# Attention stage of a one-core transformer layer: K and Q projected once per batch and restacked through DRAM

## The chip, the cores and the metric

One NeuronCore of a Trainium2 chip runs the whole layer in one launch. The metric is the device time of one execution in microseconds (us), lower is better. Engines: PE (TensorE), DVE (VectorE), ACT (ScalarE), POOL (GpSimd) and SP (SyncE, which here only issues DMAs). Each works through its own instruction list in order and waits on semaphores for the others.

## The reference

A pre-norm attention layer followed by a mixture-of-experts layer, all fp32; B = 8, S = 512, D = 128, 16 heads of 8, E = 8 experts with F = 512, two experts per token.

```python
xn = layernorm(x)
Q, K, V = (xn @ W.T + b).reshape(B, S, 16, 8).transpose(0, 2, 1, 3)   # W, b of each
scores = einsum('bhqd,bhkd->bhqk', Q, K) / sqrt(8)
out = einsum('bhqk,bhkd->bhqd', softmax(scores), V)
x = x + out.transpose(0, 2, 1, 3).reshape(B, S, D) @ Wo.T + bo
t = layernorm(x)                       # router: top 2 of 8 experts, softmax of the two logits
t2 = sum over the 2 experts of gate * (relu(t @ W1[e].T + b1[e]) @ W2[e].T + b2[e])
x = x + layernorm(t + t2) * gamma + beta
```

## The kernel before

**Two stages.** `attention` does both layer norms, attention, router and the sending of each token's row to its two experts' regions in DRAM (`sent`). `experts` loads lots of 256 rows, runs the two matmuls of an expert, scatters the results to DRAM (`results`) and at last adds and normalises them.

**Beats.** Attention is one software pipeline in steps called beats. A beat T scores one group: a query tile of 128 rows for a quad, that is 4 heads (g = 0 to 3). 4 tiles make a quad, 4 quads (16 beats, `GROUPS`) a batch, 8 batches 128 beats. In beat T:

- PE `scores` writes q x k for beat T into one of three banks (`s_psum`), and DVE `maxima` takes the negated row maximum out of each (`mneg`).
- A row maximum must be subtracted before the exponential. It becomes a row of the operand: each head has 32 partitions of `qs` and `ks`, 3 x 8 for the high and low halves of its 8 numbers and one, `SHIFT_ROW`, for the maximum against a 1. After a quad's four beats `turn` transposes `mneg` on PE (4 transposes) and DVE adds the bank to `qs`.
- PE `scores_t` writes the transposed scores of the group `ST_LAG` = 5 beats earlier into one of `ST_BANKS` = 2 banks; ACT takes the exponential into `pt`.
- PE `values` multiplies the group of `PV_LAG` = 7 beats earlier with V: 4 fp32 matmuls on 4 column groups, 8 records of the trace. One beat of PE is, in order: s0 st0 s1 st1 s2, turn, side, st2 s3 st3, values.

**Side tasks.** One task at most per beat runs in a bank of its own (`side_psum`), each waiting for the one before to be taken out. K and Q are projected once per quad (two tasks): 3 fp32r matmuls with weights already stacked as high/low (`wh`, `wl`), then ACT writes the high half masked (`hm`), DVE the stacked result. V comes twice per batch, XT and OT (transposes, split into high on ACT and low on DVE), O and X2T once. `turn_psum` is a second such bank for the maxima, for turning P x V and for the router's small matmuls.

**Order.** First 48 beats and last 41 are written out, the 80 between are five turns of a register loop of 16 beats, with waits against register values. Expert weights (`expert_weights`) are transposed in beats -8 to 3.

**Experts.** Per lot of 256 rows and for each half h: DVE `res` (result times gate, after `rows_stored[h]` says that this half's last scatter has landed), POOL `goal_now` (the destination indices, L1154), POOL `fence` L1159, POOL indirect DMA L1160. Relu of the four parts of `hid`: three on ACT (L1210), one on DVE (L1252).

Of the kernel before, what the change touches and what calls it, by code (L numbers as in the profile page):

```python
# [26 lines left out]
ds = bass.ds  # L27
# [24 lines left out]
SCORE_ROWS = 3 * HD  # L52
SHIFT_ROW = SCORE_ROWS
ST_LAG = 5
PV_LAG = 7
FIRST_BEAT = -11
LAST_BEAT = GROUPS * (B - 1) + 46
LOOP_FROM = 37
LOOPS = 5
SIDES = 14  # L60
HIGHS = 10
PLACE_STEPS = 1 + TILES + 5
S_BANKS = 3
ST_BANKS = 2
PT_SLOTS = 4


def s_bank(k):

    k %= 4 * GROUPS  # L70
    return 1 if k == 4 * GROUPS - 1 else k % S_BANKS


def s_bank_last_user(k):

    j = k - 1
    while s_bank(j) != s_bank(k):
        j -= 1
    return j


def side_task(T):

    if T % 8 == 0:
        kind, of, n = "V", T // 8, QUADS * B // 2
    elif T % 4 == 2:
        kind, of, n = "K", (T + 6) // 4, QUADS * B
    elif T % 4 == 3:
        kind, of, n = "Q", (T + 5) // 4, QUADS * B
    elif T % GROUPS == 9:  # L90
        kind, of, n = "XT", (T + 7) // GROUPS, B
    elif T % GROUPS == 13:
        kind, of, n = "OT", (T - 29) // GROUPS, B
    elif T % GROUPS == 1:
        kind, of, n = "O", (T - 33) // GROUPS, B
    elif T % GROUPS == 5:
        kind, of, n = "X2T", (T - 37) // GROUPS, B
    else:
        return None
    return (kind, of) if 0 <= of < n else None  # L100
# [3 lines left out]
for _T in range(FIRST_BEAT, LAST_BEAT + 1):  # L104
    if side_task(_T):
        SIDE[side_task(_T)] = len(SIDE)


class Beat:


    def __init__(self, T, turn=0):
        self.T, self.turn = T, turn

    def scores(self):
        return self.T if 0 <= self.T < GROUPS * B else None

    def st(self):
        n = self.T - ST_LAG
        return n if 0 <= n < GROUPS * B else None  # L120

    def pv(self):
        n = self.T - PV_LAG
        return n if 0 <= n < GROUPS * B else None

    def tiles(self, b, j=0, count=TILES):

        at = TILES * b + j
        return slice(at, at + count) if isinstance(self.turn, int) else ds(self.turn * TILES + at, count)

    def every(self, period, offset, count):

        n, r = divmod(self.T - offset, period)
        return n if r == 0 and 0 <= n < count else None

    def wait(self, eng, sem, count, per_batch):

        if isinstance(self.turn, int):
            if count > 0:
                eng.wait_ge(sem, count)  # L140
        else:
            eng.wait_ge(sem, self.turn * per_batch + count)


def expert_weights(t):

    if not isinstance(t.turn, int):
        return ()
    if -E <= t.T < 0:
        return (t.T + E,)  # L150
    if 0 <= t.T < E // 2:
        return (E + 2 * t.T, E + 2 * t.T + 1)
    return ()


def beats(eng, body):

    for T in range(FIRST_BEAT, LOOP_FROM):
        body(Beat(T))
    with eng.Fori(0, LOOPS) as turn:  # L160
        for T in range(LOOP_FROM, LOOP_FROM + GROUPS):
            body(Beat(T, turn))
    for T in range(LOOP_FROM + GROUPS * LOOPS, LAST_BEAT + 1):
        body(Beat(T))
# [31 lines left out]
class Kept:  # L196
# [7 lines left out]
    def count_turns(self, name, eng, table_ready):  # L204
# [3 lines left out]
                            for e in range(E)]  # L208


def attention(nc, x, Wq, bq, Wk, bk, Wv, bv, Wo, bo, Wr, br, W1, b1, W2, beta, kept, sent):
# [1152 lines left out]
```

## Time and profile before

| | us |
|---|---|
| median of 3 runs | 820.38 (817.01 to 851.0) |
| profiled execution | 810.76, of which span 809.0 |
| busy: PE / DVE / ACT / POOL | 671.2 / 568.6 / 464.1 / 266.7 |

The span is the time between the first and the last instruction of the profile. Busy PE time is modelled, because matmuls are pipelined, and says little of how full PE is; what ended an engine's idle time, and how long the same point of two periods are apart, say more.

### The profile page before, as it was taken

To read this page: it belongs to the slowest core of one execution; us is meant where nothing else is said; L and a number is where in the kernel's file an instruction comes from. 1 tells how busy PE (TensorE), PEld (TensorE's weight loads), DVE (VectorE), ACT (ScalarE), POOL (GpSimd) and SP (SyncE) were. 2 spreads that over 40 slices of the span, in tenths; PEclk is the share of its full clock that TensorE was granted. 3 is DMA by queue.
4 is the path that set the end of the run, shared out by engine and by line. 5 is a ranking of instruction groups with operands and counts; after the bars stand their busy time and mean duration, and the time that the engine had idled before them with its cause. 6 is when DMAs were issued, how large, how long until landed. Compare 5 with 4: busy or idle time off the path is not lost. (4 is left out here: it accounts for less than half of the span.)

```text
span 809.0 us, 15512 instructions
## 1 busy us (share of the span) xinstructions
PE 671.2 (83%) x4154; PEld 395.9 (49%) x4154; DVE 568.6 (70%) x1415; ACT 464.1 (57%) x922; POOL 266.7 (33%) x534
## 2 busy tenths in 40 slices
PE   5899999999999999999999999995119898889300
PEld 4654344444445445455445444333119888888300
DVE  4486579999999999999899998922104455455483
ACT  2345468778778778778778777761103333333142
POOL 4001000002133223222222131224535666666485
PEclk9995589999999999999999999986558999999855
DMA  7300000000000000000000000000041222212352
GB/s 240 90 0 1 0 1 1 1 1 2 1 29 0 3 23 0 3 23 0 3 23 0 3 23 1 10 18 18 17 117 50 62 62 63 63 53 60 105 161 78
DMA packets 36747, 28.54 MB, mean 35 GB/s; under 512 B 3761, under 2 KB 32480, under 8 KB 36714
## 3 DMA queue, kind: packets, MB, share of 16 engines
q1 hardware_dynamic: 30922, 18.48, 8.2%
q0 software_dynamic: 4416, 8.53, 3.0%
q10 hardware_dynamic: 1376, 1.13, 0.5%
q8 instruction: 15, 0.25, 0.1%
q14 instruction: 18, 0.15, 0.1%
HBM read 16.43 MB, written 12.22 MB: 35 GB/s over the span
## 5 line engine op out<-in xcount | busy, mean ns | idle before, releaser
L669 DVE TENSOR_REDUCE mneg<-s_psum 128x1 f32<-128x512 f32 x512 | 326.6, 682 | 56.6 <-PE s_psum L873 54.0
L530 ACT ACTIVATE pt<-st_psum 128x512 f32<-128x512 f32 x512 | 278.7, 598 | 103.2 <-PE st_psum L888 99.5
L888 PE MATMUL st_psum<-qs,ks 32*128 32x512 f32 x512 | 166.9, 449 | 7.7 <-ACT pt L530 6.1
L873 PE MATMUL s_psum<-ks,qs 32*128 32x512 f32 x512 | 161.5, 525 | 3.0 <-DVE w1l L753 1.5
L983 PE MATMUL pv_psum<-pt,vst 128*32 128x512 f32 x1024 | 146.6, 647 | 0.0
L873 PEld LDWEIGHTS s_psum<-ks,qs 32*128 32x128 f32 x512 | 66.9, 192 | 120.8 <-DVE mneg L669 90.4
L888 PEld LDWEIGHTS st_psum<-qs,ks 32*128 32x128 f32 x512 | 76.8, 193 | 59.5 <-ACT pt L530 46.6
L1210 ACT ACTIVATE hid<-h_psum,b1c 128x256 f32<-128x256 f32 x108 | 43.6, 472 | 88.1 <-PE h_psum L1328 88.1
L1337 PE MATMUL y_psum<-w2t,hid 128*128 128x128 f32 x576 | 80.6, 284 | 14.4 <-DVE hid L1252 14.3
L1160 POOL DMA_INDIRECT results<-res,goal_now x72 | 71.5, 994 | 38.8 <-issue 38.8
L1337 PEld LDWEIGHTS y_psum<-w2t,hid 128*128 128x128 f32 x576 | 71.1, 195 | 20.9 <-DVE hid L1252 20.9
L489 POOL DMA_INDIRECT sent<-xrow,placeu x64 | 62.3, 974 | 18.4 <-issue 18.4
L1263 DVE TENSOR_SCALAR res<-ysum,goals 128x128 f32<-128x128 f32 x72 | 25.5, 355 | 57.7 <-DMA results<-res,goal_now 50.2
L540 ACT ACTIVATE hm<-side_psum,bmask,bcol 128x512 fp32r<-128x512 f32 x64 | 49.9, 780 | 26.3 <-PE side_psum L837 23.8
L378 POOL TENSOR_TENSOR vareps<-moments,eps 128x4 f32<-128x4 f32 x8 | 1.6, 202 | 145.0 <-DVE moments L615 145.0
L1326 PE MATMUL h_psum<-xh,w1h 128*128 128x256 f32 x144 | 44.1, 307 | 1.2 <-DVE xl L1235 1.2
L983 PEld LDWEIGHTS pv_psum<-pt,vst 128*32 128x32 f32 x1024 | 20.6, 110 | 42.7 <-issue 42.7
L1328 PE MATMUL h_psum<-xh,w1l 128*128 128x256 f32 x144 | 41.1, 285 | 0.0
L1327 PE MATMUL h_psum<-xl,w1h 128*128 128x256 f32 x144 | 41.0, 285 | 0.0
L460 POOL TENSOR_TENSOR vareps<-moments,eps 128x4 f32<-128x4 f32 x8 | 1.6, 199 | 112.8 <-DVE moments L767 112.8
L835 PE MATMUL side_psum<-xth,wh 128*128 128x512 f32 x64 | 34.5, 539 | 2.1 <-DVE ks L715 1.6
L1314 PE MATMUL x_psum<-ident,lot 128*128 128x128 f32 x74 | 14.8, 282 | 24.5 <-DMA lot<-sent 24.5
(192 smaller groups left out, 1008.6 us busy)
## 6 DMA issues: line engine op xcount, KB each, us to landing
lot<-sent SPq DMA_DIRECT2D x37, 132.0 KB
got<-results SPq DMA_DIRECT2D x16, 256.0 KB, 3.3
xres<-in_L_attn_x_dram SPq DMA_DIRECT2D x8, 256.0 KB, 6.9
pt<-in_L_ffn_W_dram SPq DMA_DIRECT2D x1, 2048.0 KB, 14.4
out_dram<-got SPq DMA_DIRECT2D x8, 256.0 KB, 2.3
results<-res,goal_now POOLq DMA_INDIRECT x72
sent<-xrow,placeu POOLq DMA_INDIRECT x64
sent<-tail ACTq DMA_DIRECT2D x4, 132.0 KB, 3.9
```

The source lines that it names most:

```text
L489: nc.gpsimd.indirect_dma_start(out=sent, out_offset=bass.IndirectOffsetOnAxis(ap=placeu[:, j, k:k + 1], axis=0), in_=xrow[:, k, j, :], in_ ...
L530: nc.scalar.activation(pt[:, n % PT_SLOTS, g, :], st_psum[:, k % ST_BANKS, :], ACT.Exp, scale=SCALE).then_inc(exp_done, 1)
L540: nc.scalar.activation(hm[:], side_psum[:, 0, :], ACT.Identity, bias=bmask[:, QUADS * w + c:QUADS * w + c + 1], scale=bcol[:, col:col + 1] ...
L669: nc.vector.tensor_reduce(mneg[:, (n // 4) % 2, n % 4, 32 * g + SHIFT_ROW:32 * g + SHIFT_ROW + 1], s_psum[:, s_bank(k), :], AX_X, ALU.max, ...
L873: mm(s_psum[:, s_bank(k), :], qs[r, q % QUADS, P * (n % 4):P * (n % 4) + P], ks[r, q % QUADS, :], start=True, stop=True).then_inc(s_made, 1)
L888: mm(st_psum[:, k % ST_BANKS, :], ks[r, q % QUADS, P * (n % 4):P * (n % 4) + P], qs[r, q % QUADS, :], start=True, stop=True).then_inc(st_m ...
L983: ins = mm(pv_psum[32 * g:32 * g + 32, 0, :], vst[:, n % 4, 4 * (q % QUADS) + g, :], pt[:, n % PT_SLOTS, g, :], start=(n % 4 == 0), stop=( ...
L1160: nc.gpsimd.indirect_dma_start(out=results, out_offset=bass.IndirectOffsetOnAxis(ap=goal_now[:, h:h + 1], axis=0), in_=res[:, h, :], in_of ...
L1210: nc.scalar.activation(hid[:, f, :], h_psum[:, f, 0:SLOTS], ACT.Relu, bias=b1c[:, FC * e + f:FC * e + f + 1]).then_inc(relu_act, 1)
L1326: mm(dst, w1h[:, k, :], xh[:], start=True, stop=False)
L1328: mm(dst, w1l[:, k, :], xh[:], start=False, stop=True).then_inc(h_made, 1)
L1337: ins = mm(y_psum[:, h, 0:D], hid[:, f, P * h:P * h + P], w2t[:, FC * e + f, :], start=(f == 0), stop=(f == FC - 1))
```

## The change

**K and Q.** Projected once per batch, unstacked, by one fp32 matmul each of 512 columns. ACT writes the high part, DVE the low part. SP stores both (`store_parts`, 2 x 256 KB) to a DRAM tensor `parts` and loads them back (`load_parts`) head by head into the stacked layout of `ks` and `qs`, which now hold two batches: 12 loads of 64 KB for K, 12 for Q and one that clears the shift rows.
**Shift.** `mneg` is packed to 16 columns; one transpose, an ACT copy of 16 x 128, and 4 small DMAs (4 rows of 512 bytes each) write the shift rows of `qs`. DVE has no part in it.
**V, XT, OT, O.** Plain fp32: no halves; V once per batch, copied by ACT; its bias is folded into `bo`.
**Order.** `turn_psum` is gone, all side tasks use one bank; `ST_BANKS` is 3, `ST_LAG` 6, `PV_LAG` 8, the first beat -18, the last 39 after the last batch's start (was 46). All beats are written out. Expert weights are loaded after K and Q of batch 0 and transposed in beats 2 to 5.
**Experts.** All relus on ACT; `goal_now` is written by DVE in front of `res`.

```diff
-ST_LAG = 5
-PV_LAG = 7
-FIRST_BEAT = -11
-LAST_BEAT = GROUPS * (B - 1) + 46
+ST_LAG = 6
+PV_LAG = 8
+FIRST_BEAT = -18
+LAST_BEAT = GROUPS * (B - 1) + 39
-ST_BANKS = 2
+ST_BANKS = 3
+def early_tasks(T):
+    if (q := per_quad(T, 4)) is not None:
+        yield "SHIFT", q
+    if (q := per_quad(T, 13)) is not None:
+        yield "TURN", q
+    for kind, offset in (("XT", -14), ("K", -13), ("Q", -10), ("V", -2), ("OT", 26), ("O", 27), ("X2T", 31)):
+        if (b := once(T, offset)) is not None:
+            yield kind, b
+def late_tasks(T):
+    for kind, offset in (("LOGITS", 32), ("COUNTS", 36)):
...
+            def store_parts(w, b):
+                sp.wait_ge(side_done, SIDE["KQ"[w], b] + 1)
...
+                sp.dma_start(parts[b % 2, w, 0], high[:, w, :].bitcast(F32)).then_inc(parts_stored[w], 16)
+                sp.dma_start(parts[b % 2, w, 1], low[:, w, :].bitcast(F32)).then_inc(parts_stored[w], 16)
+            def load_parts(w, b):
+                z = b % 2
+                sp.wait_ge(parts_stored[w], 32 * (b + 1))
...
+                for r, part in enumerate(((0, 0, 1), (0, 1, 0))[w]):
+                    for g in range(4):
+                        at = 32 * g + HD * r
+                        sp.dma_start(dst[at:at + HD, z].bitcast(F32), by_head[z, w, g, part]).then_inc(kq_in[z], 16)
...
+            def beat(T):  # SP
+                if (q := per_quad(T, 4)) is not None:
+                    z, c = (q // QUADS) % 2, q % QUADS
+                    sp.wait_ge(side_done, SIDE["SHIFT", q] + 1)
...
+                    for j in range(TILES):
+                        sp.dma_start(qs[SHIFT_ROW:P:32, z, c, P * j:P * j + P].bitcast(F32),
+                                     shift_rows[4 * j:4 * j + 4, q % 2, :].bitcast(F32)).then_inc(shift_in, 16)
+                if (b := once(T, -13)) is not None:
+                    store_parts(0, b)
+                if (b := once(T, -10)) is not None:
+                    load_parts(0, b)
+                    store_parts(1, b)
+                if (b := once(T, -8)) is not None:
+                    load_parts(1, b)
+                if T == -8:                                # then x of batch 1, W1, W2, b1, x of the others
...
+            def scores_t(T, g):  # PE
+                if n % 4 == 0 and g == 0:
+                    pe.wait_ge(shift_in, 16 * TILES * (q + 1))
+                if k >= ST_BANKS:
+                    pe.wait_ge(exp_done, k - ST_BANKS + 1)
...
+            def beat(T):         # PE
+                scores(T, 0)
+                scores_t(T, 0)
+                scores(T, 1)
+                scores_t(T, 1)
+                for kind, of in early_tasks(T):
+                    side(kind, of)
+                scores(T, 2)
+                scores_t(T, 2)
+                scores(T, 3)
+                scores_t(T, 3)
+                values(T)
+                for kind, of in late_tasks(T):
+                    side(kind, of)
...
-                        pool.wait_ge(rows_stored[h], stored_count(u))
-                        pool.wait_ge(goals_taken, u + 2)
-                        nc.gpsimd.tensor_tensor(goal_now[:, h:h + 1], goals[:, u & (GOALS - 1), h, 0:1],
-                                                zero2[:, 0:1], ALU.add).then_inc(goals_now, 1)
-                        pool.wait_ge(goals_now, u * HALVES + h + 1)
-                        pool.wait_ge(y_done, u * HALVES + h + 1)
-                        nc.gpsimd.tensor_tensor(fence2[:], zero2[:], zero2[:], ALU.add)
+                        pool.wait_ge(y_done, (u * HALVES + h + 1) * 2)
+                        nc.gpsimd.tensor_tensor(fence2[:], zero4[:, 0:1], zero4[:, 0:1], ALU.add).then_inc(fenced, 1)
...
-                    for f in range(FC - 1):
+                    for f in range(FC):
...
+                        dve.wait_ge(fenced, u * HALVES + h + 1)
+                        nc.vector.tensor_copy(goal_now[:, h:h + 1], goals[:, u & (GOALS - 1), h, 0:1])\
+                            .then_inc(y_done, 1)
```

ACT takes a side task's bank after the third exponential of its beat, DVE after its fourth maximum; the copies out of LOGITS and COUNTS stand on DVE between the second and third maximum of the next beat.

## Rows read from the trace of the kernel before

**Rows 1.** One tile: every maximum (shortest/median/longest ns, first and last start)
```profile
L669 DVE TENSOR_REDUCE mneg<-s_psum x512: 652/680/693, 34.7 to 526.6; 128x1 f32<-128x512 f32 x171
```
**Rows 2.** Windows: stretch, its us, busy us of each engine, granted clock, DMA
```profile
58.00:62.00 4.00, 4.00 (x12) 2.22 (x11) 3.47 (x9) 2.36 (x5) 0.00 (x0) 0.50 0.01 2
...
80.00:100.00 20.00, 19.32 (x73) 6.61 (x65) 11.24 (x18) 9.47 (x18) 0.00 (x0) 0.50 0.00 0
100.00:104.00 4.00, 4.00 (x16) 1.15 (x16) 1.60 (x4) 1.40 (x3) 0.00 (x0) 0.50 0.02 4
...
150.00:250.00 100.00, 98.48 (x625) 47.33 (x617) 93.47 (x201) 78.83 (x151) 19.66 (x38) 1.00 0.02 7
```
**Rows 3.** Timeline of DVE, shift add, same beat of two batches (start, us)
```profile
245.01 0.68 DVE L691 TENSOR_TENSOR qs<-turn_psum,qs 128x512 fp32r<-128x512 f32 x1
...
304.97 0.68 DVE L691 TENSOR_TENSOR qs<-turn_psum,qs 128x512 fp32r<-128x512 f32 x1
```
**Rows 4.** Timeline of PE: P x V, first and last of seven late beats; half clock
```profile
503.20 1.06 PE L983 MATMUL pv_psum<-pt,vst 128*32 128x512 f32 x8
...
523.16 1.06 PE L983 MATMUL pv_psum<-pt,vst 128*32 128x512 f32 x8
...
539.47 1.94 PE L983 MATMUL pv_psum<-pt,vst 128*32 128x512 f32 x8
```
**Rows 5.** Timeline of DVE and ACT inside such a late beat (idle before, releaser)
```profile
514.71 1.29 DVE L669 TENSOR_REDUCE mneg<-s_psum 128x1 f32<-128x512 f32 x2 [0.39 <-PE s_psum L873]
...
514.94 2.27 ACT L530 ACTIVATE pt<-st_psum 128x512 f32<-128x512 f32 x4 [1.06 <-PE st_psum L888]
```
**Rows 6.** Groups of instructions by line and shape: busy us, mean ns, idle before
```profile
L540 ACT ACTIVATE hm<-side_psum,bmask,bcol 128x512 fp32r<-128x512 f32 x64 | 49.9, 780 | 26.3 <-PE side_psum L837 23.8
...
L715 DVE SCALAR_TENSOR_TENSOR qs<-side_psum,bcol,hm 128x512 fp32r<-128x512 f32 x32 | 23.7, 742 | 3.9 <-ACT hm L540 3.9
...
L691 DVE TENSOR_TENSOR qs<-turn_psum,qs 128x512 fp32r<-128x512 f32 x32 | 21.8, 681 | 2.0 <-PE turn_psum L904 1.9
...
L729 DVE TENSOR_TENSOR vst<-side_psum,bvb 128x256 f32<-128x256 f32 x16 | 6.6, 414 | 0.0
...
L722 DVE TENSOR_TENSOR xtl<-side_psum,xth 128x512 fp32r<-128x512 f32 x8 | 5.4, 680 | 0.1
```
**Rows 7.** Timeline of the start: SP's time to issue, and the first normalisation
```profile
2.80 0.43 SPq L354 DMA_DIRECT2D xn<-in_L_attn_Wo_dram  x1
...
3.66 0.22 SPq L356 DMA_DIRECT2D xn<-in_L_attn_bq_dram  x1
...
8.85 1.70 ACT L565 ACTIVATE xn<-xres,shift,rstd 128x128 f32<-128x128 f32 x4
...
13.30 9.08 SPq L364 DMA_DIRECT2D xres<-in_L_attn_x_dram  x7
```
**Rows 8.** DMA issues: size, us from issue to landing
```profile
xn<-in_L_attn_Wk_dram SPq DMA_DIRECT2D x1, 64.0 KB, 2.4
```
**Rows 9.** Timeline after the last beats: second normalisation of the last batch
```profile
561.56 0.38 DVE L767 BATCH_NORM_AGGREGATE moments<-stats 128x2 f32<-128x6 f32 x4
...
569.06 0.21 POOL L460 TENSOR_TENSOR vareps<-moments,eps 128x4 f32<-128x4 f32 x1
```
**Rows 10.** Timeline of one lot of the expert stage
```profile
663.45 0.99 POOL L1160 DMA_INDIRECT results<-res,goal_now  x1 [0.53 <-issue]
...
665.93 0.29 DVE L1263 TENSOR_SCALAR res<-ysum,goals 128x128 f32<-128x128 f32 x1 [1.26 <-DMA results<-res,goal_now]
...
666.48 0.20 POOL L1154 TENSOR_TENSOR goal_now<-goals,zero 128x1 uint32<-128x1 uint32 x1
666.77 0.19 POOL L1159 TENSOR_TENSOR fence<-zero 128x2 uint32<-128x2 uint32 x1
...
666.98 1.38 PE L1337 MATMUL y_psum<-w2t,hid 128*128 128x128 f32 x10 [0.31 <-DVE hid L1252]
...
667.49 0.99 POOL L1160 DMA_INDIRECT results<-res,goal_now  x1 [0.53 <-issue]
```

More of the change, by code:

```diff
@@ L103 @@
+def late_tasks(T):
+    for kind, offset in (("LOGITS", 32), ("COUNTS", 36)):
+        if (b := once(T, offset)) is not None:
+            yield kind, b
 SIDE = {}
 for _T in range(FIRST_BEAT, LAST_BEAT + 1):
[L105 to L142, printed above, removed]
@@ L145, in expert_weights @@
[L145 to L164, printed above, removed]
+    for _task in (*early_tasks(_T), *late_tasks(_T)):
+        SIDE[_task] = len(SIDE)
@@ L367, in _ @@
+            for T in range(FIRST_BEAT, LAST_BEAT + 1):
+                beat(T)
             sp.wait_ge(later_loaded, 16)
@@ L524, in beat @@
+            def beat(T):
+                if (q := per_quad(T, 12)) is not None:
+                    act.wait_ge(pv_made, 4 * q + 4)
+                    if q >= 1:
+                        act.wait_ge(side_made, SIDE["TURN", q - 1] + 1)
+                    nc.scalar.copy(pvs[:], pv_psum[:, 0, :]).then_inc(pv_copied, 1)
+                n = st_of(T)
                 for g in range(4):
@@ L553, in beat_and_gates @@
-            def beat_and_gates(t):
-                if t.T == -8:
-                    act.wait_ge(cols_ready, 1)
-                beat(t)
-                if (b := t.every(GROUPS, 41, B)) is not None:
-                    t.wait(act, gap_done, b + 1, 1)
-                    nc.scalar.activation(gexp[:], gap[:], ACT.Exp).then_inc(gexp_done, 1)
-                if (b := t.every(GROUPS, -9, B)) is not None:
-                    t.wait(act, shift_done, b + 1, 1)
+                    if g == 1 and (b := once(T, 35)) is not None:
+                        act.wait_ge(gap_done, b + 1)
+                        nc.scalar.activation(gexp[:], gap[:], ACT.Exp).then_inc(gexp_done, 1)
@@ L764, in route @@
                     ins.then_inc(stats2_done, 1)
-                if t.every(GROUPS, 35, B) is not None:
+                if once(T, 29) is not None:
                     for j in range(TILES):
@@ L853, in _, with columns @@
[L853 to L861 removed]
+            pe.wait_ge(w_ready, 1)
+            def columns():
+                pe.wait_ge(b_loaded, 96)
+                pe.wait_ge(consts_ready, 1)
+                pe.wait_ge(bvb_ready, 1)
+                mm(st_psum[:, 0, 384:384 + E], ones[:], brrow[:], start=True, stop=True)
+                nc.tensor.transpose(st_psum[:, 0, 400:400 + E], wrraw, ident[0:E, 0:E])
+                mm(st_psum[:, 0, 256:384], bvb, wt[:, 3, :], start=True, stop=False)
+                mm(st_psum[:, 0, 256:384], ones[:], borow, start=False, stop=True).then_inc(cols_made, 1)
@@ L1009, in beat @@
                     ins.then_inc(turned, 1)
-                if t.T == 2:
-                    pe.wait_ge(b1_loaded, 16)
-                    nc.tensor.transpose(turn_psum[:, 0, 0:E * FC], b1raw, ident[0:E * FC, 0:E * FC])\
-                        .then_inc(b1_turned, 1)
-            beats(pe, beat)
+            for T in range(FIRST_BEAT, LAST_BEAT + 1):
+                beat(T)
             kept.count_turns("tensor", pe, table_ready)
```

787 lines of the change are left out of this document (333 added, 454 removed).

## The prediction

> **What bounds the kernel now.** I read first where the maxima begin and end, which gives the length of the scoring part: 34.7 to 526.6 us, 491.9 us for 128 beats [rows 1]. Then the busy time by windows: in a steady 100 us DVE is busy 93.47 us and ACT 78.83 us; from about 58 to 104 us the granted clock is 0.50 of full, that is the level of 1.2 GHz, with PE busy throughout, and DVE works only 11.24 of 20 us there [rows 2]. The same beat of two neighbouring batches is 59.96 us apart, 3.75 us a beat [rows 3]. So over a batch DVE works 0.935 x 60 = 56.0 us, ACT 0.788 x 60 = 47.3 us.
>
> DVE isn't the whole story. Near the end, where no K or Q is projected any more, beats stay 3.33 us apart (seven in a row, 503.20 to 523.16) [rows 4], although DVE and ACT both stand idle in them, 0.39 and 1.06 us [rows 5]. That is a ring through PE and ACT: with two banks the last transposed score of a beat needs the second exponential, behind it PE is taken for 1.06 us by P x V, and only then comes the first transposed score of the next beat, with two more exponentials until the ring closes. It is a floor under each beat in which DVE has little to do.
>
> **The change, steady part, per batch.** Durations are means of [rows 6] where no other group is named.
>
> DVE loses: K and Q, 8 instructions of 0.742 become 2, 6 x 0.742 = 4.45; the shift adds, 4 x 0.681 = 2.72; V, 2 x 0.414 = 0.83; the low halves of XT and OT, 2 x 0.680 = 1.36. Sum 9.36. Neighbouring records overlap by some 0.07 us each, which takes about 1 us back: 56.0 - 8.4 = 47.6 us stay.
> ACT loses 6 of 8 `hm` of 0.780, 4.68, and gains one V copy (nearest row: an exponential of the same size, 2.27 / 4 = 0.57 [rows 5]) and four 16 x 128 copies for the shift, between 0.1 and 0.6 each; I take 0.25, since few rows are read: 47.3 - 4.68 + 0.6 + 1.0 = 44.2 us.
> The ring: a third bank asks for the first exponential instead of the second, 2.27 / 4 = 0.57 us less [rows 5]: 3.33 - 0.57 = 2.76, x 16 = 44.2 us.
> PE's new single matmuls of 512 fp32 columns aren't in the trace. Such a one costs no more than the four column groups of P x V together, 1.06 us at full clock and 1.94 at half [rows 4], and more than nothing; I take the upper end. They are four (K, Q, V, O alike) in place of 24 + 24 + 12 short ones, and lie beside DVE's backlog of up to three banks.
>
> So three limits lie within 3.4 us of one another, where before one stood alone. The pitch will not be the largest of them. Before, it was 60.0 - 56.0 = 4.0 us above DVE's work, and I keep 4.0. Two new losses come on top. In the beats 14, 15 and 0 of a batch ACT has bunched work: 12 exponentials of 0.57, two normalisations of 1.70 [rows 7], five passes over 128 x 512 (V, X2T, two copies, pvs) of some 0.57 and a shift copy, 13.3 us against DVE's 12 maxima of about 0.64 [rows 5] and some statistics, 9 us. A lead of three banks hides 1.7, and part of the rest replaces losses already counted: +2. And the router's two reads share the side bank: PE may not turn P x V until DVE has read logits (counts) between its second and third maximum, and then DVE has no score left to work on while PE turns. That is about 0.7 us twice, +1.4. Pitch 47.6 + 4.0 + 2 + 1.4 = 55.0 us, 3.44 a beat.
>
> The shift's own path must fit in the beats between SHIFT and the first transposed score that needs it, two beats, 6.9 us, less the transpose's place in its beat, about 1. ACT copies after its third exponential (behind pvs, some 2.7 us into the beat), SP issues four DMAs of 0.22 to 0.43 us [rows 7], the last lands up to 2.4 us after its issue [rows 8]: 2.7 + 0.25 + 4 x 0.25 + 2.4 + hops 0.2 = 6.5 us after the beat's start, against 6.9. It is hidden, with 0.4 us to spare. Queued behind a late SHIFT on PE are all further scores of both kinds, so DVE and ACT too would run dry once their banks are empty, about 1 to 2 us later.
>
> SP per batch issues 4 stores, 25 loads and 16 shift DMAs. At 0.43 us, the row for 64 KB, the 12 loads of K take 5.2 us, less than the two beats (6.9) before the next SHIFT on SP. DMA engines were 2% busy [rows 2]. All this I cost at nothing; uncovered it is the second and third rival.
>
> By the Trainium skill ("DMA: Bandwidth & Descriptors", Rules for kernel authors, "Use all 16 engines") a DMA whose outermost dimension is 8, as these loads have, runs on at most 8 of the 16 engines. No row here shows such a transfer. Were the 2.4 us of the whole 64 KB load all transfer and doubled, each of the two loads in the starting chain would be late by at most 2.4 us, and the sum would be 761 instead of 756; in the steady part it would stay hidden.
>
> The 128 beats: 122 of them are taken at the new pitch, 122/16 x (60.0 - 55.0) = -38 us. The first six hold the expert weights now: 8 DVE instructions of 0.68 us and a wait for W1 in beat 2, while the old beats 0 to 3 had the W2 half of it: +2. The stretch at half clock [rows 2] stays as it is in my sum. Bounds: without it, DVE at 11.24 per 20 us instead of 93.5% loses 8 us per 20, so -16; twice as long, +16.
>
> **Start.** Old first score 34.7. New chain: normalised rows at 10.6 [rows 7] (DVE's blank of `qs` first, +0.3); transposes and copy 1.9; K matmul 1.9; high and low 0.78 + 0.74; store, 0.9 of issue and 2.4 to landing; 12 loads 5.2; Q's store 0.9 + 2.4; 13 loads 5.6 and 2.4 to landing: 36.0. The Q matmul hides behind K's loads. +1.5 us; bounds -1 (issue at 0.22) and +8.
>
> **Tail.** DVE had the last batch's moments at 561.94, but POOL took them at 569.06 because it was still sending the batch before [rows 9]. Sends now start 7 beats earlier in relation to the scores and end before: -7.1. One low half (0.68) and a third of O's short matmuls go too: -2. The lag grows by one beat, made good by shorter beats: 0. What is late next is the last batch's own send, unchanged. Sum -9, bounds -2 and -14.
>
> **Experts.** The ring today is POOL: indirect 0.99, `goal_now` 0.20, fence 0.19, issue gap 0.53, hops 0.1, makes 2.02 a half, 4.04 a lot [rows 10]. Without `goal_now` POOL alone would need 3.5. Then the latency rules: from the indirect DMA's start 2.48 us to DVE (663.45 to 665.93), a copy in front of `res` 0.1 to 0.2, `res` 0.29, hop 0.1, fence 0.19, 0.53 of issue: about 3.76. PE waits for DVE's part of `hid` today (0.31) [rows 10]; on ACT, which isn't held up by landings, it comes sooner. 36 lots x 0.28 = -10 us. Bounds: -20 (POOL's limit) and +7 (copy paid, nothing gained).
>
> **Sum** against the profiled span: 809 - 38 + 2 + 1.5 - 9 - 10 = 755.5, say 756. The profile itself took 810.76, the median of the runs shown is 820.38, 1.014 times the span, so the forecast for the median is 756 x 1.014 = 766 us.
>
> **Rivals.**
> 1. *The shift arrives late.* PE waits at each quad's first transposed score. For: only 0.4 us of slack by my own sum, and the DMAs are SBUF to SBUF, which no row shows. Against: banks and ACT's spare time absorb part. With 1.0 us lost per quad, 32 in all, 788 us of span, median 799.
> 2. *SP is the bottleneck* (the other side). The only row with many DMAs in sequence shows 9.08 / 7 = 1.3 us each [rows 7]. At that price K's 12 loads take 15.6 us, the SHIFT behind them on SP is 8.7 us late, and Q's 13 loads (17 us) reach past the next SHIFT too, by about 3: some 11 us per batch, x 7.5 = +82, less about 12 that banks absorb, so 826, median 838. By the same count it makes the kernel slower than before from about 1.1 us per issue on; below 0.57 it costs nothing. Against: those seven stood behind 4 MB of weights, with 4 times the bytes each.
> 3. *Better balance.* No half-clock stretch, and bunches of ACT absorbed: pitch 53 (-15) and -16: 725, median 735.
> 4. *The ring stays.* If the third bank doesn't loosen it and beats stay at 3.33 at least, heavier ones above, pitch 57: +15, 771, median 782.
>
> **Chances.** Forecast 0.50, late shift 0.14, SP 0.07, better balance 0.12, ring 0.17. The likeliest one's own range, from start, tail, experts and half the clock term, is 745 to 787. The range that should hold 8 in 10 takes in rivals 3 and 1: 730 to 805. A measurement can tell about 2%, that is 804 and 837 against 820.38. Faster takes all but the upper part of the late shift and SP: 0.86; within 2%: 0.08 (late shift above 804, SP milder); slower: 0.06.
>
> **What would show it.** Right: the last maximum near 490 us; the same beat of two batches 55 us apart; DVE's idle time spread in small pieces; `st_psum` matmuls not waiting for `qs` DMAs; 3.76 us between every second indirect scatter. Wrong: long PE waits before L888's successor released by a DMA (rival 1), SP's issues in unbroken rows across SHIFT (rival 2), beats of exactly 3.33 us (rival 4), first score after 44 us. The weakest step is the assumption that losses of 4 us carry over when three limits lie side by side.

## Result: 1.24 times the time of before, and the profile after

| | before | after |
|---|---|---|
| median, us | 817.59 (10 runs, 800.6 to 851.0) | 1010.21 (10 runs, 990.81 to 1020.39) |
| ratio | | 1.2385, interval 1.2249 to 1.252 |
| profiled span | 809.0 | 995.2 |
| first score to last maximum [rows 1] | 34.7 to 526.6 = 491.9 | 53.1 to 719.5 = 666.4 |
| last maximum to first scatter of results | 85.3 | 81.2 |
| first to last scatter | 147.5 | 144.0 |
| after the last scatter | 49.6 | 50.5 |

The forecast was 766 us (range 730 to 805). Some runs of either kernel are a few per cent longer at a lower granted clock; here and below, ratios and their intervals go by the others.

The 186.2 us between the two spans are 18.4 at the start, 174.5 in the scoring part, -4.1 in the tail, -3.5 in the experts and 0.9 at the end. The page of the kernel after (engines' busy time; granted clock in 40 slices of the span, 9 is full, 5 is half) and the row of its maxima:

```profile
span 995.2 us, 13292 instructions
...
PE 821.8 (83%) x3718; PEld 398.3 (40%) x3718; DVE 500.5 (50%) x1321; ACT 452.0 (45%) x943; POOL 255.9 (26%) x461
...
PEclk9996555555555555555555575556957599999955
...
L634 DVE TENSOR_REDUCE mneg<-s_psum x512: 657/680/693, 53.1 to 719.5; 128x1 f32<-128x512 f32 x171
```

From the fourth slice on the clock row is 5 nearly throughout. The windows (stretch, its us, busy us of PE, PE's weight loads, DVE, ACT, POOL, granted clock, DMA share, GB/s) give its size:

```profile
60.00:100.00 40.00, 34.81 (x139) 19.54 (x139) 27.10 (x44) 20.95 (x39) 0.00 (x0) 0.72 0.55 130
...
150.00:250.00 100.00, 97.29 (x357) 36.62 (x358) 55.10 (x124) 49.70 (x100) 8.22 (x22) 0.50 0.17 34
...
450.00:550.00 100.00, 97.29 (x362) 37.07 (x361) 53.77 (x122) 49.12 (x98) 16.21 (x31) 0.50 0.19 37
```

Before stood at clock 1.00 in the same stretch, with DVE at 93.47 [rows 2]. Now TensorE works at its level of 1.2 GHz for over 400 us on end, is busy 97% of the time in the records, and DVE is nearly half idle. The waits over the whole span (engine, what it waited to make, who released it: us in total, times, longest) say the same:

```profile
ACT pt L541 <- PE st_psum L817: 300.7, 214, 3.7
DVE mneg L634 <- PE s_psum L801: 274.6, 201, 3.6
```

So does one beat on PE and DVE (start, duration, idle before and what ended it). P x V takes 1.94 us, the half-clock duration of [rows 4]:

```profile
303.70 1.29 DVE L634 TENSOR_REDUCE mneg<-s_psum 128x1 f32<-128x512 f32 x2 [0.18 <-PE s_psum L801]
304.13 1.94 PE L875 MATMUL pv_psum<-pt,vst 128*32 128x512 f32 x8
...
308.63 1.29 DVE L634 TENSOR_REDUCE mneg<-s_psum 128x1 f32<-128x512 f32 x2 [3.64 <-PE s_psum L801]
...
310.07 1.12 PE L831 MATMUL side_psum<-ident,pvs 128*128 128x128 f32 x4 [1.05 <-DVE logits L678]
```

The copy of the shift rows on ACT marks the quads; one batch of after is 394.28 - 304.62 = 89.66 us, against 59.96 [rows 3] and the 55.0 forecast:

```profile
304.62 0.24 ACT L507 CAST shift_rows<-side_psum 16x128 fp32r<-16x128 f32 x1
328.75 0.24 ACT L507 CAST shift_rows<-side_psum 16x128 fp32r<-16x128 f32 x1
351.51 0.24 ACT L507 CAST shift_rows<-side_psum 16x128 fp32r<-16x128 f32 x1
372.72 0.24 ACT L507 CAST shift_rows<-side_psum 16x128 fp32r<-16x128 f32 x1
394.28 0.24 ACT L507 CAST shift_rows<-side_psum 16x128 fp32r<-16x128 f32 x1
```

### The profile page after: what moved, and what is told of

The parts are those of the page before. It is cut to its first block and busy times, and to the rows that moved or that the text cites. A ratio compares the mean times of both kernels' runs of the same rounds, so it can differ in the third digit from the quotient of the medians.

```text
span 995.2 us, 13292 instructions
## 1 busy us (share of the span) xinstructions
PE 821.8 (83%) x3718; PEld 398.3 (40%) x3718; DVE 500.5 (50%) x1321; ACT 452.0 (45%) x943; POOL 255.9 (26%) x461
## 5 line engine op out<-in xcount | busy, mean ns | idle before, releaser
L541 ACT ACTIVATE pt<-st_psum 128x512 f32<-128x512 f32 x512 | 285.0, 596 | 301.3 <-PE st_psum L817 300.7
L875 PE MATMUL pv_psum<-pt,vst 128*32 128x512 f32 x1024 | 234.9, 1011 | 0.0
L801 PE MATMUL s_psum<-ks,qs 32*128 32x512 f32 x512 | 203.7, 753 | 36.9 <-DMA qs<-ks 26.6
L801 PEld LDWEIGHTS s_psum<-ks,qs 32*128 32x128 f32 x512 | 77.0, 270 | 267.0 <-DVE mneg L634 167.4
L817 PEld LDWEIGHTS st_psum<-qs,ks 32*128 32x128 f32 x512 | 88.1, 306 | 13.2 <-ACT pt L541 7.1
L1097 ACT ACTIVATE hid<-h_psum,b1c 128x256 f32<-128x256 f32 x144 | 56.9, 473 | 67.4 <-PE h_psum L1213 67.4
L1220 PE MATMUL y_psum<-w2t,hid 128*128 128x128 f32 x576 | 72.2, 280 | 0.0
L485 POOL DMA_INDIRECT sent<-xrow,placeu x64 | 62.3, 973 | 18.4 <-issue 18.4
L875 PEld LDWEIGHTS pv_psum<-pt,vst 128*32 128x32 f32 x1024 | 25.5, 137 | 75.5 <-issue 48.5
L831 PE MATMUL side_psum<-ident,pvs 128*128 128x128 f32 x128 | 34.3, 420 | 13.5 <-DVE counts L683 6.5
L1146 DVE COPY goal_now<-goals 128x1 uint32 x72 | 11.1, 154 | 60.1 <-DMA results<-res,goal_now 53.5
```

The source lines that it names most:

```text
L485: nc.gpsimd.indirect_dma_start(out=sent, out_offset=bass.IndirectOffsetOnAxis(ap=placeu[:, j, k:k + 1], axis=0), in_=xrow[:, k, j, :], in_ ...
L541: nc.scalar.activation(pt[:, n % PT_SLOTS, g, :], st_psum[:, k % ST_BANKS, :], ACT.Exp, scale=SCALE).then_inc(exp_done, 1)
L801: mm(s_psum[:, k % S_BANKS, :], qs[r, b % 2, c, P * (n % 4):P * (n % 4) + P], ks[r, b % 2, c, :], start=True, stop=True).then_inc(s_made, 1)
L817: mm(st_psum[:, k % ST_BANKS, :], ks[r, b % 2, c, P * (n % 4):P * (n % 4) + P], qs[r, b % 2, c, :], start=True, stop=True).then_inc(st_mad ...
L875: ins = mm(pv_psum[32 * g:32 * g + 32, 0, :], vst[:, b % 2, n % 4, 4 * (q % QUADS) + g, :], pt[:, n % PT_SLOTS, g, :], start=(n % 4 == 0), ...
L1097: nc.scalar.activation(hid[:, f, :], h_psum[:, f, 0:SLOTS], ACT.Relu, bias=b1c[:, FC * e + f:FC * e + f + 1]).then_inc(relu_act, 1)
```

## Experiments

**Theories on the clock.** A: the change took away the K and Q projections of each quad, six matmuls with operands on all 128 rows of TensorE's array; each matmul that is left in most beats works on 32 rows (scores) or writes 32 columns (P x V), and with those alone the clock isn't granted. (The two kinds were not tested apart.) B: it depends on the history, that is on the gap before the first score. C: the waits and the new order cost the time, the clock follows them.

### Putting work over 128 rows back, or taking it away

`fill6` is after plus six matmuls per quad whose result nobody reads:

```diff
+            def fill(T, first, last, beats, count):
+                if T % 4 not in beats or not first <= T < last:
+                    return
+                done = sum(1 for t in range(FIRST_BEAT, T) for _ in (*early_tasks(t), *late_tasks(t)))
+                pe.wait_ge(side_done, done)
+                for _ in range(count):
+                    mm(side_psum[:, 0, :], kept.w1h[:, 8, :], kept.w1h[:, 0:4, :].rearrange("p c d -> p (c d)"),
+                       start=True, stop=True)
...
+                fill(T, 6, 128, (2, 3), 3)      # PE's beat, ahead of the side tasks
```

> The changed kernel with work added to PE only: in each third and fourth beat of a quad three fp32r matmuls of 128 x 128 by 512 columns whose results nobody reads, in the place where the kernel before had its K and Q projections. Theory A (the clock stays at 1.2 GHz because the change took dense matmuls out of each quad): the granted clock comes back to 1.0 in the steady part, quads fall from 21.4 us to 13 to 15, the whole to about 790 to 820 us. Theory B (the clock was lost in the start and only its history matters) or C (the changed order of waits costs the time, whatever the clock): the six matmuls cost 6 x 0.43 us per quad at half clock, 32 quads, so about 80 us more than the changed kernel's 1010.

Measured: 923.73 us median, 1.148 of before (1.130 to 1.166). More work for PE, and 86 us less than after. A alone had expected a gain, but of another size: the 790 to 820 us and the steady 1.00 that it forecast were missed. PE's beat ahead of a fall of the clock, and windows behind it:

```profile
488.97 0.50 PE L817 MATMUL st_psum<-qs,ks 32*128 32x512 f32 x1 [0.97 <-ACT pt L541]
489.40 1.83 PE L875 MATMUL pv_psum<-pt,vst 128*32 128x512 f32 x8
```

```profile
490.00:510.00 20.00, 18.95 (x68) 8.62 (x60) 7.91 (x26) 8.01 (x17) 1.40 (x2) 0.50 0.01 2
511.00:517.00 6.00, 5.19 (x33) 2.00 (x33) 4.94 (x14) 4.30 (x9) 0.00 (x0) 0.99 0.23 88
517.00:527.00 10.00, 8.93 (x29) 3.42 (x25) 4.45 (x9) 3.26 (x6) 2.25 (x10) 0.50 0.27 40
```

The clock is up and down: in most batches it falls twice, near beat 0 for some 20 us and, after 7 us at full, for 10 more. Ahead of the first fall stands a wait of 0.97 us, ahead of the second none above 0.45. `fill6_early` is the same call with `fill(T, 6, 48, (2, 3), 3)`.

> The same added matmuls, but only in beats 6 to 47. Theory A: the clock is full while they are there and falls within a batch after they end; quads of 13 to 15 us up to beat 47 and about 21 after it, in all some 930 to 960 us. Theory B (history): once warm it stays warm, about 800 us. Theory C: no quad below 21 us.

975.21 us in a single run, 15 more than A's upper bound. Windows: the clock is mostly up while the added matmuls run and at half when they have ended. So a clock that was up doesn't stay up, which is what B says it does.

```profile
150.00:250.00 100.00, 93.85 (x515) 41.04 (x512) 72.06 (x159) 63.72 (x128) 16.35 (x31) 0.90 0.30 55
...
350.00:450.00 100.00, 96.24 (x361) 37.56 (x360) 53.67 (x124) 50.20 (x102) 18.83 (x34) 0.50 0.17 33
```

`warm_start` puts 14 unread matmuls into the gap before the first score and none later (`for _ in range(14): mm(side_psum[:, 0, :], wt[:, 0, :], xt[:], ...)` at T = -1).

> The changed kernel with 14 fp32 matmuls of 512 columns added only in the gap in which PE waits for the first K and Q (24 to 51 us), nothing added later. Theory B: the clock is up when scores begin and stays, 800 us or less. Theory A: it may be up for the first beats and is lost again, the steady part stays at 0.50 and 21.4 us a quad, total within 2% of 995 in the profile.

1017.3 us in a single run, last maximum 738.0: nothing gained. As a test of B it is weak, for it didn't bring a high clock to the first score. The added matmuls ended 11.70 us before it; the clock was 1.00 from 31 to 44 us and 0.50 from 45 to 52, and the first scores take 0.79 us each, the time of half clock:

```profile
25.36 14.87 PE L898 MATMUL side_psum<-xt,wt 128*128 128x512 f32 x28 [0.67 <-ACT vst L520]
51.93 0.79 PE L801 MATMUL s_psum<-ks,qs 32*128 32x512 f32 x3 [11.70 <-DMA qs<-ks]
```

What speaks against B is `fill6_early`, and after itself, which stood at 1.00 from 64 to 70 us and again from 81 to 87 and lost it both times. `fill6_thin` is `fill6` with both operands cut to `kept.w1h[0:32, ...]`.

> The kernel fill6 with the same six unread matmuls a group of four beats, of the same 512 columns and type, but from 32 rows (partitions 0 to 31) instead of 128. Theory A, as dense work: what kept the clock in fill6 was the work of all 128 rows, not the time that TensorE spends; then 32 rows don't keep it: granted clock 0.50 in 150 to 250, about 990 to 1030 us. Rival F (columns and busy time alone count): like fill6, clock 0.8 and 915 to 935 us.

1040.93 us in a single run. Two windows of it, and the whole scoring part of after, `fill6` and `fill6_thin`, in this order:

```profile
150.00:250.00 100.00, 98.95 (x357) 41.23 (x357) 51.87 (x117) 47.40 (x95) 5.98 (x12) 0.50 0.17 33
...
450.00:550.00 100.00, 92.70 (x421) 38.80 (x419) 60.04 (x135) 54.14 (x108) 25.39 (x49) 0.70 0.25 50
```

```profile
60.00:719.50 659.50, 633.35 (x2452) 245.38 (x2452) 377.98 (x832) 339.97 (x673) 100.71 (x193) 0.54 0.19 39
...
60.00:641.70 581.70, 542.56 (x2636) 235.69 (x2638) 374.89 (x831) 335.11 (x674) 100.64 (x193) 0.79 0.22 44
...
60.00:762.90 702.90, 676.16 (x2637) 291.73 (x2640) 378.98 (x832) 339.74 (x674) 100.66 (x193) 0.57 0.18 37
```

The same number of matmuls with the same columns gave 0.57 from 32 rows and 0.79 from 128 rows, where after has 0.54. The thin ones aren't wholly without effect: twice, from 455 to 500 and from 605 to 640 us, the clock was up in that run. But PE's busy time in the records isn't it; the rows at work matter. The Trainium skill ("TensorE: Matmul & The Clock Gate", Part 1) lets the gate follow how busy TensorE has lately been. Taken as the busy time of the records, the trace of after doesn't agree: 97.29 of 100 us busy, and 0.50; the measurement decides.

The opposite, on before: `before_one` leaves out two of the three products of each K and Q projection, those with the low halves, so that its K and Q are less exact.

```diff
-                    ins = split3(side_psum[:, 0, :], wh[:, w, c, :], wl[:, w, c, :], xth[:], xtl[:])
+                    ins = mm(side_psum[:, 0, :], wh[:, w, c, :], xth[:], start=True, stop=True)
```

> The kernel before, with only one of the three products of each K and Q projection (it leaves the products with the low halves out), so four fp32r matmuls fewer in each quad and nothing else changed. Theory A: the granted clock falls to 0.50 for large parts of the attention stage and the time rises, to 900 us and more. Theory B or C: no more than before, some us less than 818.

853.89 us in a single run, under the 900 that A had expected. Single runs of before reach 851 us, so that one run proves nothing; the same kernel again:

> The kernel before_one once more (before without the two products of each K and Q projection that hold a low half, so K and Q are less exact). Its single run took 853.89 us at a mean clock of 0.80, but single runs of before itself reach 851. Theory A: its runs lie at 835 to 860 us where before's lie at 805 to 820, ratio 1.03 to 1.05. Rival: that one run was disturbed, and the kernel takes 790 to 815 us, 0.97 to 1.00 of before, since it has less work.

879.79 us median, 4 runs from 848.87 to 917.81, beside 8 of before from 799.11 to 847.11. The lowest lies above before's highest, with less work to do; it is more than the 835 to 860 I expected, and the runs spread too widely for a ratio. A window of the first run:

```profile
150.00:250.00 100.00, 97.70 (x506) 43.96 (x507) 78.60 (x174) 66.23 (x126) 19.63 (x38) 0.76 0.02 6
```

Clock 0.76 where before had 1.00 [rows 2]. None of its falls in the steady part has a wait of PE above 0.81 us ahead of it, and this one, at 237 us, none above 0.44:

```profile
236.55 0.50 PE L873 MATMUL s_psum<-ks,qs 32*128 32x512 f32 x1 [0.44 <-DVE mneg L669]
```

```profile
238.00:270.00 32.00, 32.00 (x129) 14.41 (x123) 19.05 (x46) 17.50 (x35) 6.06 (x12) 0.50 0.00 0
```

This is the strongest support for A: a part of the change's saving, alone in the old kernel, makes it slower. It is a part only: one 128-row matmul per projection is still there for every quad, more than after has, which fits the smaller loss.

### What makes the clock fall, once there is enough of such work

`fill12`: `fill(T, 6, 128, (0, 1, 2, 3), 3)`, twice the unread work.

> The kernel after with three unread 128x128x512 matmuls in every beat from 6 to 127 (twelve a group of four beats, where the six of the kernel fill6 gave clock 0.80 and 924 us). Theory A: the more dense work, the more seldom the clock falls behind the ACT bunch at the end of a batch: clock 0.5 only for short stretches, attention clock above 0.9, 860 to 890 us. Rival E (the falls come from the waits of TensorE in the bunch, whatever it computes otherwise): the clock falls once a batch as with six, and at half clock the 3 x 0.43 us more a beat cost time: 930 to 960 us.

925.57 us median, 1.112 of before (1.097 to 1.127). The median is that of `fill6`; by the ratios (1.148 there) it is a little better. Its clock in the attention part is higher (0.98 in 450 to 550, 0.83 in 350 to 450, where `fill6` had 0.84 and 0.76), but the added work costs time. A's 860 to 890 was missed. Windows and PE's timeline at a fall, with ACT's bunch at the end of a batch:

```profile
424.00:428.00 4.00, 3.14 (x21) 1.61 (x21) 1.81 (x4) 3.86 (x10) 2.06 (x2) 0.95 0.01 4
428.00:432.00 4.00, 3.60 (x15) 2.23 (x15) 0.69 (x3) 0.27 (x1) 0.39 (x1) 0.50 0.00 1
...
428.40 1.65 PE L885 MATMUL side_psum<-w1h 128*128 128x512 f32 x3 [1.24 <-DVE logits L678]
```

ACT works 3.86 of 4 us, PE stands 1.24 us for the router's read in the shared side bank, and the clock falls there. The order is not that of cause and effect, though: 0.95 in the window up to 428 puts the fall at 427.6, and the wait, which ends at 428.40, began at 427.2. Nor does every such wait bring a fall: at 378.25 PE had stood 1.27 us for the counts, and the clock was 1.00 from 376 to 388. `calm_fill6` thins this bunch in `fill6`:

```diff
-                if (b := once(T, -16)) is not None:           # ACT: first normalisation, now beat 1
+                if (b := once(T, -16) if T < 0 else once(T, -15)) is not None:
...
-                if (b := once(T, 31)) is not None:            # ACT: two copies of normalised rows
+                if (b := once(T, 34)) is not None:            # the second one at 35
...
-                maxima(T, 0)                                  # DVE: now behind the reads of LOGITS, COUNTS
-                maxima(T, 1)
```

> The kernel fill6 with the bunch on ACT at a batch's end thinned: the first normalisation goes from beat 0 to beat 1, the two copies of the normalised rows from beat 15 to beats 2 and 3, and DVE reads the router's two results ahead of its first maximum, not between the second and the third. In fill6 the clock fell once a batch right behind that bunch, after waits of TensorE for ACT of 0.7 and 1.0 us, and behind the wait of 1.24 us for the router's read in the kernel fill12. Theory G (these waits are what lets the clock fall): fewer falls, clock 0.88 or more, a batch 66 to 70 us instead of 75, 880 to 900 us. Rival H (six matmuls are too few in some beats whatever the waits): 915 to 930 us, clock 0.80.

890.22 us median (864.72 to 931.95, 4 runs, mean clock 0.77 to 0.85 and not G's 0.88). Its median is 34 us under that of `fill6`, and three of its runs lie under all four of `fill6`, which leans to G, but the runs spread so widely that the gain's size is open. In its profile four quads on end at full clock, from the shift copy at 435.62 to that at 494.99, take 13.7, 15.3, 15.8 and 14.5 us, together 59.4; the shortest four, from 128.61, take 58.3. `calm` is the same without unread matmuls.

> The kernel after with the bunch on ACT thinned as in calm_fill6, without any unread matmul. Theory A (too little work over all 128 rows; waits only decide when the clock falls, not whether): granted clock 0.50 in 150 to 250 us and on average of the attention part below 0.6, 970 to 1010 us. Rival C (waits behind the bunch are the cause): clock above 0.75 in 150 to 550 and 900 us or less.

981.24 us in a single run, some 10 us under the lowest of after, clock 0.50 in 150 to 250 us, PE busy 99.07 of it. Without the work over 128 rows the clock is down even where PE hardly waits, so C falls as the cause. What decides the moment of a fall isn't shown: waits stand ahead of many, but in `fill6` and `before_one` some falls had none above 0.45 us ahead of them.

`before_fill` asks whether before's own half-clock stretch [rows 2] can be cured so; in `Beat` T, ahead of `turn` and `side`:

```diff
+                if 4 <= t.T < 24 and t.T % 4 in (0, 1):
+                    pe.wait_ge(side_done, sum(1 for T in range(FIRST_BEAT, t.T) if side_task(T)))
+                    for _ in range(3):
+                        mm(side_psum[:, 0, :], kept.w1h[:, 8, :],
+                           kept.w1h[:, 0:4, :].rearrange("p c d -> p (c d)"), start=True, stop=True)
```

> The kernel before with three unread 128x128x512 matmuls in beats 4, 5, 8, 9, 12, 13, 16, 17, 20 and 21, the beats of the first quads that project nothing; before had a stretch at granted clock 0.50 from 57 to 106 us. Theory A: the clock doesn't fall there or comes back sooner, last maximum 526.6 - 10 to 20 = 507 to 517 us, time 0.98 to 0.99 of before's. Rival E (the fall comes from waits at the start of the pipeline, whatever TensorE computes): stretch and time unchanged, or 2 to 5 us longer by the ten groups of 1.0 us.

1.0046 of before (0.998 to 1.012). In its profile, of a run of 828.7 us, the clock is back at about 80 us, not 106, and dips later (0.80 in 350 to 450). The earlier return proves nothing: in `before_experts` below, without any unread matmul, it is back at 70. No gain; A's 0.98 to 0.99 was missed.

Its windows also show 0.50 in 36 to 50 us, where those of before show 1.00. That is no difference: before's own scores take 0.79 us there, the time of half clock, and 0.49 from 51.37 on. The trace holds no clock level ahead of 51.2 us. So before too began its scores at half clock, at 33.9 us, and had the full clock for 7 us ahead of the stretch of [rows 2]:

```profile
46.47 0.79 PE L873 MATMUL s_psum<-ks,qs 32*128 32x512 f32 x1
...
51.37 0.49 PE L873 MATMUL s_psum<-ks,qs 32*128 32x512 f32 x1
```

### Late shift rows

`spread` issues K's and Q's loads four by four over six beats (the loop over `r` in `load_parts` split over beats 10, 9, 7 and 6, 5, 3 ahead of the batch); `spread_fill6` and `spread_fill12` add the unread matmuls.

> The kernel after with the K and Q loads of batches 1 to 7 issued four at a time in beats 10, 9 and 7 (K) and 6, 5 and 3 (Q) ahead of the batch, instead of twelve at once, so that nothing of them lies ahead of the four shift rows of a beat in the queue. Theory A (too little dense matmul work, so the clock is granted at half): no change, 990 to 1020 us, clock 0.50 in the window 150 to 250, since the beats are bound by TensorE at 1.2 GHz, whose own time covers a late shift. Rival D (late shift rows empty TensorE for 1 to 3 us a batch, and it is these gaps that cost the clock): clock above 0.8 through the attention and 850 us or less.

> The kernel fill6 (six unread 128x128x512 matmuls a group of four beats) with the K and Q loads spread as in the kernel spread. fill6 had waits of 3.05 us and 0.74 us for shift rows, after one of which the clock fell. Theory A with late shifts as a second cause: no wait of TensorE for shift_rows above 0.5 us, one or two falls of the clock fewer, 895 to 915 us against 924. Rival E (the ACT bunch alone makes the falls): 920 to 930 us.

> Both: three unread matmuls in every beat, and the K and Q loads spread. Theory A: attention at full clock nearly throughout, groups of four beats at 13.7 to 14.5 us, so scoring part of about 31 x 14.2 = 440 us where before had 492 and after 666; first maximum at 53; 53 + 445 + tail and experts 275 = 775 us span, 780 to 800 us of time, that is below before. Rival E: 900 us or more.

1020.91, 992.36 and 987.78 us (the last over 4 runs, 955.18 to 1002.79), against 1010.21, 923.73 and 925.57 without the spread. The two with unread matmuls went the wrong way by 60 us and more; `spread` lies within 1 us of the longest run of after (990.81 to 1020.39). In `fill6` two waits for shift rows stood out, 0.74 and 3.05 us, and the clock fell behind the longer one; in `spread_fill6` there are five waits of PE for them, 19.3 us in sum. One of them, SP's issues and PE's wait:

```profile
170.47 2.86 SPq L334 DMA_DIRECT2D ks<-parts  x8
174.63 2.18 SPq L345 DMA_DIRECT2D qs<-shift_rows  x4
...
182.78 0.79 PE L822 MATMUL st_psum<-qs,ks 32*128 32x512 f32 x1 [4.28 <-DMA qs<-shift_rows]
```

My spread had put the next loads in front of the shift's DMAs: they land 6 us after their last issue, behind eight loads of 64 KB and with twelve more issued after them. That is rival 1, real, but it was seen only where TensorE ran at full clock; in after no score waits for shift rows.

### The start

`start_order` stores the Q parts of batch 0 before K's loads are issued; `start_w` moreover holds x of batch 1, W1, W2 and the rest back until K and Q have landed:

```diff
                 if (b := once(T, -10)) is not None:
+                    if b == 0:
+                        store_parts(1, b)
                     load_parts(0, b)
-                    store_parts(1, b)
+                    if b > 0:
+                        store_parts(1, b)
...
                 if T == -8:
+                    sp.wait_ge(kq_in[0], 16 * KQ_LOADS)      # start_w alone
```

> The kernel after with the Q parts of batch 0 stored before K's loads are issued. In after the store of Q went out at 25.79 us behind K's twelve loads and landed at 36.1. My reading (a store stands behind the loads in the same DMA queues, and the loads move only some 70 GB/s): Q's loads can be issued at about 27 us right behind K's, both sets together need 2 x 11 us from 22 to 24 us on, first score at 45 to 47 us instead of 51.2, and the time 5 us less. Rival: the two sets share nothing and run side by side, first score at 38 to 41 us. Second rival: no change (the store was late for another reason).

> The kernel start_order (Q parts of batch 0 stored ahead of K's loads) with x of batch 1, W1, W2 and all later loads issued only when K and Q of batch 0 have landed. In start_order the DMA engines were busy 1.07 of the time from 36 to 52 us with W1 and W2 beside the restack, and the first score came no sooner than in after. Theory I (the 24 loads were held up by W1 and W2): at 67 to 140 MB/ms, 1.5 MB from 23.5 us are there at 38 to 42 us, first score at 39 to 43 us; the weights then make beats 2 to 5 wait some 8 to 15 us, so the last maximum gains less than 10 us. Theory J (the 24 loads limit themselves, since each runs on half of the engines): first score at 45 us or later.

First maximum 54.1 and 54.0 us, no sooner than after's 53.1; times 986.63 and 1015.33, single runs. In after, and then in `start_w`:

```profile
21.67 4.07 SPq L333 DMA_DIRECT2D ks<-parts  x12
25.79 0.34 SPq L319 DMA_DIRECT2D parts<-high  x1
36.09 4.07 SPq L333 DMA_DIRECT2D qs<-parts  x12
...
51.23 0.80 PE L801 MATMUL s_psum<-ks,qs 32*128 32x512 f32 x3 [26.56 <-DMA qs<-ks]
```

```profile
32.00:36.00 4.00, 0.00 (x0) 0.00 (x0) 0.00 (x0) 0.00 (x0) 0.00 (x0) 1.00 0.54 66
...
56.00:60.00 4.00, 4.00 (x10) 2.03 (x9) 4.00 (x7) 1.57 (x4) 1.26 (x1) 1.00 1.06 292
...
49.95 0.80 PE L805 MATMUL s_psum<-ks,qs 32*128 32x512 f32 x3 [25.28 <-DMA qs<-ks]
```

With nothing beside them the 24 loads move 66 GB/s at a DMA share of 0.54 (window 32 to 36), and take from 23.5 to 49.9 us, 1.1 us each, where the later weight loads reach 292 GB/s at 1.06. This is theory J: the loads limit themselves. The Trainium skill ("DMA: Bandwidth & Descriptors", Rules for kernel authors, "Use all 16 engines"), weighed in the prediction, has such loads on at most 8 of the 16 engines; the share agrees. But the rate is lower by 4.4 and not by 2; no run here shows where the rest goes.

### The expert stage alone

`before_experts` is before with the function `experts` of after, in two sets of runs.

> The kernel before with the expert stage of after and nothing else changed. The prediction gave this edit -10 us (4.04 to 3.76 a lot, 36 lots). The trace of after has 3.93 a lot. If that lot time is the edit's own: -4 us, 0.995 of before. If after's attention stage has nothing to do with the lots and my sum was right: -10 us, 0.988. Rival: the order of DVE's copy, result and goals makes it no faster once the lots follow before's own start: 1.00.

> The kernel before_experts once more: two of its undisturbed runs were 796.45 and 799.12 against 806 to 817 of nine of before, too few for an interval. If the expert stage of after is 4 us shorter on its own (3.9 a lot in its trace, 4.04 before): ratio 0.995 with an interval that reaches 1 or just less. If the two runs were typical: 0.982 to 0.985, more than the lots can explain.

Medians 811.48 beside 815.35, and 812.58 beside 813.33; for the second set the ratio is 0.987 (0.976 to 0.998). The scatters in the trace of the first:

```profile
L1152 POOL DMA_INDIRECT results<-res,goal_now x72: 992/992/1086, 601.1 to 744.6; - x72
```

143.5 us from first to last, before 147.5: the edit's own gain is 4 us by the trace, 0.5%, which the interval holds. More than that isn't shown to be the edit's. This profile's span is 794.7 us, 14.3 under before's, but 10.8 of them lie ahead of the first scatter (601.1 against 611.9), where the edit does nothing; there the first half-clock stretch ended at 70 us and not at 106. It is the one part of the change that looks worth keeping.

## Why the prediction was wrong

**The step that failed** is one clause of the sum: "The stretch at half clock [rows 2] stays as it is in my sum", with bounds of 16 us either way. I read 0.50 in [rows 2] as an episode of the start. It was a state that this kernel falls into with little work over 128 rows, and the change took most of that work from all other beats: 0.54 over the scoring part of after, 0.79 with such work put back. (Whether before's own early stretch has the same reason isn't shown; `before_fill` didn't settle it.) The size was within reach of the same rows: at half clock DVE got through 11.24 us of work in 20 [rows 2], so the 47.6 us of a batch that I forecast would take 47.6 / 0.562 = 85 us, against 89.66 measured. That it comes so near is in part luck, for at half clock PE sets the beat, and the change altered PE's work too. I also costed PE's saving as work off the critical path, worth nothing either way; no rival had it as a loss.

Point by point:

- *DVE and ACT per batch.* Forecast 47.6 and 44.2 us; measured about 0.551 x 89.66 = 49.4 and 0.497 x 89.66 = 44.6. Right to 4% and 1%, and without effect, since neither is the limit.
- *Pitch 55.0.* Measured 89.66. Even at full clock it isn't shown: the shortest four quads with unread matmuls took 58.3 us. Those cost PE about 0.95 us per three, 7.6 a batch, so what the changed stage would take at full clock without them stays open. No run had it: without them the clock is down.
- *The ring and the third bank* (rival 4): hidden by the clock, not tested.
- *Losses I named on top*, ACT's bunch and the router's reads in the side bank (+2 and +1.4): both are in the traces (0.97 us for ACT, 1.05 to 1.24 us for `logits`), of about that size. In `fill6` the clock fell near them and stayed at half for some 20 us; that they are what brings the fall isn't shown.
- *Shift* (rival 1): forecast hidden with 0.4 us to spare. The four issues take 2.12 us, not 1.0; it was late behind a backlog of loads at full clock. *SP* (rival 2): refuted, 12 loads in 4.07 us, 0.34 each.
- *Start +1.5*: my 34.7 was the first maximum, the first score of before started at 33.9. Measured +17.3 to the first score (51.2), +18.4 to the first maximum. K's loads were issued in 4.07 us, where I took 5.2; but Q's store, issued at 25.79, let Q's loads go only at 36.09, and the last landing came 10 us after the last issue, where I had 2.4. I had a bound of +8 and the rule of the Trainium skill named above, which I let cost at most 2.4 us a set; the mis-sized term is the transfer itself, 1.1 us per load instead of 0.43.
- *Tail -9*: -4.1. The step was right: POOL took the last moments 0.7 us after they were ready, not 7, as the next rows show (send of the batch before, then `vareps`; moments ready at 757.90). What took back the rest wasn't separated; part of it ran at half clock.

```profile
757.52 0.38 DVE L716 BATCH_NORM_AGGREGATE moments<-stats 128x2 f32<-128x6 f32 x4
...
757.61 0.95 POOL L485 DMA_INDIRECT sent<-xrow,placeu  x1 [0.31 <-issue]
758.58 0.21 POOL L456 TENSOR_TENSOR vareps<-moments,eps 128x4 f32<-128x4 f32 x1
```

- *Experts -10*: -3.5 in after, -4.0 alone. Halves alternate, 1.84 and 2.09 us, a lot 3.93 instead of 3.76 [rows 10]. The first rows are POOL's, the others DVE's:

```profile
860.51 0.99 POOL L1047 DMA_INDIRECT results<-res,goal_now  x1 [0.53 <-issue]
862.35 0.99 POOL L1047 DMA_INDIRECT results<-res,goal_now  x1 [0.53 <-issue]
864.44 0.99 POOL L1047 DMA_INDIRECT results<-res,goal_now  x1 [0.53 <-issue]
...
863.22 0.15 DVE L1146 COPY goal_now<-goals 128x1 uint32 x1 [1.48 <-DMA results<-res,goal_now]
```

One half follows the landing, as forecast, but its `goal_now` comes 2.71 us after the scatter two places back was begun (860.51 to 863.22), where I had 2.48; the other half follows POOL's own 1.84.

## What to carry to other kernels

Before work is taken from TensorE, look at what the rest of the beat runs on: where each matmul of scores and P x V uses a quarter of the array, the projections beside them may be what holds the clock at 2.4 GHz, and removing them can nearly double the time of every other matmul (P x V here 1.06 to 1.94 us). A stretch at granted clock 0.50 with PE busy throughout should not be carried over unchanged as an episode; ask which matmuls are missing in it, and put "clock at half everywhere" among the rivals, priced by half-clock rows. At the start of a trace compare the clock row with the duration of a known matmul: before showed 1.00 there while its scores took the time of half clock. Restacking through DRAM in slices of 8 partitions must be costed by its transfer, and anything short and urgent must not be issued behind it.

## What the runs showed of the hardware

- The granted clock stayed at 0.50 for over 400 us with PE busy 97% in the records (99% in `calm`). Over the scoring part it was 0.54 in after, 0.79 with unread matmuls from 128 rows, 0.57 with the same from 32 rows.
- Waits of TensorE stood ahead of some falls (0.97 and 3.05 us in `fill6`), but others had none above 0.45 us (`fill6`, `before_one`), and a wait of 1.27 us in `fill12` passed without one.
- A score matmul takes 0.79 us at granted clock 0.50 and 0.49 at 1.00, P x V of four column groups 1.94 and 1.06.
- 64 KB loads into 8 partitions: 66 GB/s, share of the DMA engines 0.54 (`start_w`). Four DMAs of 2 KB issued behind eight of them had landed 6 us after the last issue (`spread_fill6`).
